# Gate row loaded once and spread by TensorE; biases on SyncE's queue; instruction orders changed

### Which function is being tuned?

```python
x = x + _L0_xattn_ref(_layernorm(x, axis=-1), ctx_2048, mask_BxS2_bk0)
x = x + _L0_ffn_ref(_layernorm(x, axis=-1), Wg, W0a, b0a, W0b, b0b, W1a, b1a, W1b, b1b)
...
scores = softmax(einsum('bsh,eh->bse', x, Wg))
top_expert = argmax(scores)
h0 = gelu(x @ W0a.T + b0a); out0 = h0 @ W0b.T + b0b
h1 = relu(x @ W1a.T + b1a); out1 = h1 @ W1b.T + b1b
return where(top_expert == 0, out0, out1)
```

### Which lines change?

The two gate rows are loaded to one partition, subtracted there, and a product with a row of ones puts the difference on all partitions in PSUM, from where VectorE copies it. The first readout waits for that copy, since it writes the same bank. The loads of the biases go from ScalarE's queue to SyncE's, behind the second ctx load. `ones_f` is one more fill. The lists of all engines but SyncE are put in another order, and the number of filler products goes from 329 to 384. The diff, cut; left out are the semaphores' declarations and the later parts of the lists of GpSimd, ScalarE, VectorE and TensorE, in which steps only change places. Among them on ScalarE: `wi_hi(0)` comes ahead of `centre(9)` and `wi_hi(1)` between `centre(13)` and `centre(14)`, where both had stood between `centre(12)` and `centre(13)`; `wo_hi(0)` and `wo_hi(1)` come on either side of `bend(0, 0)` and `keep_x2t(1)`, where `wo_hi(1)` had stood ahead of `keep_x2t(0)`.

```diff
-        gate_rows = sb("gate_rows", [P, E, D])
+        gate_rows = sb("gate_rows", [1, E, D])
+        gate_row = sb("gate_row", [1, D])
+        ones_f = sb("ones_f", [1, P])
...
+            def load_biases():
+                sp.dma_start(b_in_sb[:, :], b_in).then_inc(b_in_loaded, 16)
+                sp.wait_ge(raw_zero, 1)
+                for i in (0, 32):
+                    sp.dma_start(b_out_raw[i:i + 1], b_out).then_inc(b_out_loaded, 16)
...
             load_ctx(1)
+            load_biases()
             load_ctx_t(2)
...
+                act.wait_ge(bias_ready, 2)
                 act.copy(bias_sel[:, u % 2:u % 2 + 1], act_bias[:, bass.ds(expert, 1)])
                 act.copy(wi_sel[:, u % 2:u % 2 + 1], wi_all[:, bass.ds(expert, 1)].bitcast(F32)).then_inc(wi_chosen, 1)
...
             act.dma_start(mask_u8[:, :], mask.rearrange("h b s -> (h b) s")).then_inc(mask_loaded, 16)
-            act.wait_ge(raw_zero, 1)
-            for i in (0, 32):
-                act.dma_start(b_out_raw[i:i + 1], b_out).then_inc(b_out_loaded, 16)
-            act.dma_start(gate_rows[:, :, :], gate_w.to_broadcast([P, E, D])).then_inc(gate_loaded, 16)
-            act.dma_start(b_in_sb[:, :], b_in).then_inc(b_in_loaded, 16)
+            act.dma_start(gate_rows[:, :, :], gate_w).then_inc(gate_loaded, 16)
             centre(0)
             centre(1)
             keep_xc_t(0)
@@ -576,110 +585,110 @@
             centre(3)
             exps(0)
             exps(1)
+            keep_xc_t(1)
+            keep_probs_t(ATT[0])
+            biases()
             centre(4)
             centre(5)
-            keep_probs_t(ATT[0])
-            keep_xc_t(1)
             centre(6)
-            biases()
-            centre(7)
-            keep_xc_t(2)
             exps(2)
             exps(3)
+            keep_xc_t(2)
+            centre(7)
+            add_square(0)
+            keep_probs_t(ATT[1])
             keep_xc_t(3)
-            keep_probs_t(ATT[1])
             centre(8)
-            add_square(0)
+            add_square(1)
+            wi_hi(0)
             centre(9)
-            add_square(1)
             exps(4)
+            centre(10)
             add_up(ATT[0])
-            centre(10)
             exps(5)
...
             def set_gate():
                 dve.wait_ge(gate_loaded, 16)
-                dve.tensor_tensor(gate_diff[:, :], gate_rows[:, 0], gate_rows[:, 1], ALU.subtract
-                                  ).then_inc(gate_diff_ready, 1)
+                dve.tensor_tensor(gate_row[:, :], gate_rows[:, 0], gate_rows[:, 1], ALU.subtract
+                                  ).then_inc(gate_row_done, 1)
+
+            def keep_gate():
+                dve.wait_ge(gate_spread, 1)
+                dve.tensor_copy(gate_diff[:, :], ps_read[0][:, 0:D]).then_inc(gate_diff_ready, 1)
...
             dve.memset(zeros[:, :], 0.0).then_inc(zeros_ready, 1)
+            dve.memset(ones_f[:, :], 1.0).then_inc(ones_f_ready, 1)
             dve.memset(b_out_raw[:, :, :], 0.0).then_inc(raw_zero, 1)
             dve.memset(batch_of[:, :, :, :], 0.0).then_inc(batch_zero, 1)
             dve.memset(ones_bf[:, :], 1.0).then_inc(ones_ready, 1)
@@ -860,135 +874,136 @@
             dve.memset(act_bias[:, 1], NEG).then_inc(bias_zero, 1)
             first_stats(0)
             first_stats(1)
+            set_penalty()
             first_stats(2)
             first_stats(3)
-            set_penalty()
+            set_gate()
             score_max(ATT[0])
             set_shift(ATT[0])
             first_stats(4)
             first_stats(5)
+            set_scale(ATT[0])
             first_stats(6)
-            set_scale(ATT[0])
-            set_gate()
+            keep_gate()
...
+            def spread_gate():
+                pe.wait_ge(ones_f_ready, 1)
+                pe.wait_ge(gate_row_done, 1)
+                pe.matmul(ps_read[0][:, 0:D], ones_f[:, :], gate_row[:, :], start=True, stop=True).then_inc(gate_spread, 1)
...
+                else:
+                    pe.wait_ge(gate_diff_ready, 1)
...
             turn_xc(0)
             keep_warm(6)
             scores(ATT[0])
+            keep_warm(4)
             pe.wait_ge(xc_t_done, 1)
             turn_xc(1)
-            keep_warm(9)
+            spread_gate()
             turn_probs(ATT[0])
-            keep_warm(9)
+            keep_warm(7)
+            scores(ATT[1])
             readout(ATT[0])
+            keep_warm(20)
             pe.wait_ge(xc_t_done, 2)
             turn_xc(2)
-            scores(ATT[1])
-            keep_warm(25)
+            keep_warm(12)
+            turn_probs(ATT[1])
+            keep_warm(9)
             pe.wait_ge(xc_t_done, 3)
             turn_xc(3)
-            keep_warm(4)
-            turn_probs(ATT[1])
+            keep_warm(3)
+            readout(ATT[1])
+            keep_warm(5)
             pe.wait_ge(xc_t_done, 4)
             rank(ATT[0])
             scores(ATT[2])
-            readout(ATT[1])
-            keep_warm(18)
+            keep_warm(33)
             pe.wait_ge(total_done, 1)
             turn_xc(4)
-            keep_warm(16)
+            keep_warm(28)
             turn_probs(ATT[2])
-            keep_warm(11)
-            readout(ATT[2])
             pe.wait_ge(xc_t_done, 5)
             turn_xc(5)
-            keep_warm(11)
+            keep_warm(15)
+            scores(ATT[3])
+            readout(ATT[2])
+            keep_warm(15)
             pe.wait_ge(xc_t_done, 6)
             rank(ATT[1])
-            scores(ATT[3])
-            keep_warm(32)
+            keep_warm(26)
+            turn_probs(ATT[3])
             pe.wait_ge(total_done, 2)
             turn_xc(6)
-            keep_warm(37)
-            turn_probs(ATT[3])
+            keep_warm(19)
             pe.wait_ge(xc_t_done, 7)
             turn_xc(7)
-            keep_warm(6)
             readout(ATT[3])
+            keep_warm(13)
             pe.wait_ge(xc_t_done, 8)
             rank(ATT[2])
             scores(ATT[4])
-            keep_warm(12)
+            keep_warm(40)
+            turn_probs(ATT[4])
+            keep_warm(8)
             pe.wait_ge(total_done, 3)
             turn_x2n(0)
-            keep_warm(22)
-            first_product(0, 0)
-            keep_warm(10)
-            turn_probs(ATT[4])
-            keep_warm(5)
             readout(ATT[4])
+            keep_warm(28)
             pe.wait_ge(x2t_lo_done, 1)
             rank(ATT[3])
+            first_product(0, 0)
             first_product(0, 1)
-            keep_warm(40)
+            keep_warm(31)
             pe.wait_ge(total_done, 4)
             turn_x2n(1)
-            keep_warm(16)
+            keep_warm(22)
             first_product(1, 0)
             pe.wait_ge(x2t_lo_done, 2)
             turn_x2n(2)
```

More of the change, by code:

```diff
@@ L172, in xattn_ffn @@
         penalty_ready = sem("penalty_ready")
+        ones_f_ready = sem("ones_f_ready")
+        gate_row_done = sem("gate_row_done")
+        gate_spread = sem("gate_spread")
         gate_diff_ready = sem("gate_diff_ready")
@@ L402, in _ @@
             second_scale(ATT[0])
+            scatter(0)
             first_scale(ATT[3])
-            scatter(0)
+            first_scale(ATT[4])
+            scatter(1)
             second_scale(ATT[1])
-            scatter(1)
             scatter(2)
             scatter(3)
-            first_scale(ATT[4])
             second_scale(ATT[2])
-            second_norm(0)
             scatter(4)
@@ L414, in _ @@
             scatter(6)
+            second_norm(0)
             scatter(7)
@@ L431, in _ @@
             send(0, 1)
+            send(1, 0)
+            send(1, 1)
             second_norm(5)
-            send(1, 0)
             second_norm(6)
-            send(1, 1)
+            second_norm(7)
             send(2, 0)
             send(2, 1)
-            second_norm(7)
             send(3, 0)
@@ L578, in _ @@
             exps(1)
+            keep_xc_t(1)
+            keep_probs_t(ATT[0])
+            biases()
             centre(4)
             centre(5)
-            keep_probs_t(ATT[0])
-            keep_xc_t(1)
             centre(6)
-            biases()
-            centre(7)
-            keep_xc_t(2)
             exps(2)
             exps(3)
+            keep_xc_t(2)
+            centre(7)
+            add_square(0)
+            keep_probs_t(ATT[1])
             keep_xc_t(3)
-            keep_probs_t(ATT[1])
             centre(8)
-            add_square(0)
+            add_square(1)
+            wi_hi(0)
             centre(9)
-            add_square(1)
             exps(4)
+            centre(10)
             add_up(ATT[0])
-            centre(10)
             exps(5)
+            centre(11)
+            keep_xc_t(4)
             exps(6)
             exps(7)
-            keep_xc_t(4)
-            centre(11)
+            centre(12)
+            add_square(2)
+            keep_xc_t(5)
             keep_probs_t(ATT[2])
-            add_square(2)
+            centre(13)
+            wi_hi(1)
+            centre(14)
```

(138 more changed lines are left out.)

### Where does the old version spend its time?

The page is one execution under the profiler, slowest core; times in us unless marked ns, Lnnn a source line. Parts: engine busy times, 40 slices in busy tenths (PEclk is TensorE's granted clock), DMA queues, the critical chain, the costliest instruction groups (busy, mean ns, idle before and its releaser), DMA issues.

```text
span 110.9 us, 3110 instructions
## 1 busy us (share of the span) xinstructions
PE 97.0 (87%) x1080; PEld 90.3 (81%) x1080; DVE 72.6 (65%) x219; ACT 77.9 (70%) x189; POOL 58.1 (52%) x79
## 2 busy tenths in 40 slices
PE   3947998988989999978989999989999999999800
PEld 4936787857977986957989999979999999999700
DVE  6414878968896797959699476748196674252710
ACT  0724995998998999796998799779397724565000
POOL 2923030586836775787067774498357117444060
PEclk9996799999999999999999999999999999999995
DMA  1899999997222131532240233512511102202011
GB/s 50 249 264 390 422 378 404 387 368 288 90 54 91 34 116 48 157 136 101 81 114 3 72 125 110 157 45 80 127 64 47 53 0 95 95 6 95 0 47 47
DMA packets 8835, 15.22 MB, mean 137 GB/s; under 512 B 1266, under 2 KB 5362, under 8 KB 8564
## 3 DMA queue, kind: packets, MB, share of 16 engines
q1 hardware_dynamic: 6944, 10.52, 27.7%
q0 software_dynamic: 1536, 4.23, 10.8%
q10 hardware_dynamic: 340, 0.27, 1.7%
HBM read 10.79 MB, written 4.23 MB: 135 GB/s over the span
## 4 chain that ended last, share of the span: by engine, by line
PE 44%; ACT 16%; SPq 11%; DMA 10%; issue 7%; DVE 6%; ACTq 1%; POOLq 1%; POOL 1%; DVEq 0%
DMA x_sb<-x 10%; PE ps_y L1143 7%; PE ps_y L1135 7%; PE ps_y L1137 7%; PE ps_hid L1096 6%; PE ps_hid L1098 6%; PE ps_hid L1102 6%; ACT wi_sel L462 3%; SPq L273 3%; ACT square L499 3%; SPq L270 3%; ACT probs L484 2%; SPq L267 2%; SPq L279 2%; PE ps_turn L1071 2%
## 5 line engine op out<-in xcount | busy, mean ns | idle before, releaser
L1004 PE MATMUL ps_y<-zeros 128*128 128x128 bf16 x329 | 24.2, 234 | 1.7 <-POOL ident L387 1.7
L381 POOL DMA_INDIRECT out<-out_sb,slot_rows x16 | 16.7, 1046 | 15.6 <-DVE out_sb L816 7.9
L1004 PEld LDWEIGHTS ps_y<-zeros 128*128 128x128 bf16 x329 | 22.1, 106 | 2.5 <-DVE zeros L854 1.6
L809 DVE TENSOR_TENSOR hid_lo<-hid,hid_hi 128x512 fp32r<-128x512 f32 x18 | 12.7, 708 | 10.7 <-ACT hid_hi L547 10.2
L367 POOL DMA_INDIRECT routed<-rows,place x16 | 16.4, 1023 | 5.4 <-issue 4.5
L1135 PE MATMUL ps_y<-wo_all,hid_hi 128*128 (+1 forms) x72 | 17.9, 282 | 0.0
L1137 PE MATMUL ps_y<-wo_all,hid_hi 128*128 (+1 forms) x72 | 17.9, 282 | 0.0
L375 POOL TENSOR_SCALAR x2n<-slot_rows 128x256 f32<-128x256 f32 x16 | 10.6, 667 | 9.5 <-DMA slot_rows<-routed 9.4
L547 ACT CAST hid_hi<-hid 128x512 fp32r<-128x512 f32 x18 | 11.2, 623 | 6.1 <-DVE hid L799 3.6
L1096 PE MATMUL ps_hid<-x2t_hi,wi_sel 128*128 128x256 f32 x56 | 14.2, 290 | 0.3 <-DVE hid L799 0.3
L799 DVE SCALAR_TENSOR_TENSOR hid<-ps_hid,bias_sel,curve 128x256 f32<-128x256 f32 x28 | 12.0, 475 | 3.8 <-ACT curve L527 3.6
(11 more groups left out here) (95 smaller groups left out, 194.3 us busy)
## 6 DMA issues: line engine op xcount, KB each, us to landing
slot_rows<-routed SPq DMA_DIRECT2D x8, 260.0 KB, 2.9
x_sb<-x SPq DMA_DIRECT2D x8, 256.0 KB, 8.5
ctx_t_sb<-ctx_t SPq DMA_DIRECT2D x8, 256.0 KB, 7.0
ctx_sb<-ctx SPq DMA_DIRECT2D x8, 256.0 KB, 9.2
wi<-w_in SPq DMA_DIRECT2D x1, 1024.0 KB, 8.8
wo<-w_out SPq DMA_DIRECT2D x1, 1024.0 KB, 12.2
gate_rows<-gate_w ACTq DMA_DIRECT2D x1, 256.0 KB, 6.6
routed<-rows,place POOLq DMA_INDIRECT x16, 2.7
```

Of the source, the lines that this page charges most:

```text
L381: pool.indirect_dma_start(out, bass.IndirectOffsetOnAxis(ap=ids, axis=0), out_sb[:, s % 2, t], None).then_inc(stored[s % 2], 16)
L809: dve.tensor_tensor(hid_lo[:, q], hid[:, q], hid_hi[:, q].bitcast(F32), ALU.subtract).then_inc(hid_lo_done, 1)
L1004: pe.matmul(ps_y[1][:, 0:P], zeros[:, :], zeros[:, :], start=True, stop=True)
```

### How fast was the old version?

| | before |
|---|---|
| time, median of 3 | 114.0 us (113.51 to 114.26) |
| profiled execution, its own time | 112.75 us |
| its span | 110.9 us |
| TensorE busy (share of the span) | 97.0 us (87%) |
| ScalarE busy | 77.9 us (70%) |
| VectorE busy | 72.6 us (65%) |
| GpSimd busy | 58.1 us (52%) |
| DMA packets | 8835, 15.22 MB |

### Did it help?

Run time went up by 3.8%.

| | before | after |
|---|---|---|
| time, median of 4 | 114.13 us (113.51 to 115.6) | 118.54 us (117.72 to 120.36) |
| profiled execution, its own time | 112.75 us | 118.88 us |
| its span | 110.9 us | 116.8 us |
| TensorE busy | 97.0 us | 102.2 us |
| ScalarE busy | 77.9 us | 78.5 us |

The ratio after to before is 1.038, with a 95% interval of 1.028 to 1.048: the change makes the kernel slower by 3.8%. Medians and ranges here can have disturbed executions in them (120.36 us after, 115.6 us before), which every ratio leaves out.

A forecast was written before the change was run, and what follows sets the result against it. Loads were taken to bound the kernel until about 25 us, ScalarE to about 58 us, then TensorE; -0.65 - 0.8 + 0.4 = -1.05 us gave 113.0 us, between 111.6 and 114.5 us in 8 of 10 cases.

The forecast's parts named there:

- The new order should win back about 0.8 us of ScalarE's idle time: ScalarE, 14 to 26 us: a weight split moved ahead and an earlier penalty win back 0.8 of 1.8 us idle.
- The load of 256 KB less makes the last x tiles land 0.65 us earlier: Loads: gate load shrinks from 256.0 KB to 2 KB, at 382 GB/s about 0.65 us less transfer.
- Moving the split of w_out shortens nothing by itself: Weight splits: moving that of w_out, and the second and third choices of weights, gives no gain by itself.
- 55 more fillers mostly fall into waits, 0.4 us: TensorE: 55 more fillers at 60 ns, 3.3 us, mostly in its waits; counted as 0.4 us.
- The strongest way to the other side: Biases behind the ctx loads land at 15 us, ScalarE stands still 1.5 us, no idle time won back: 115.2 us.
- The end moves only as far as the last stage starts earlier or later: Last stage, from about 58 us: TensorE leads, its products are the same in both kernels, so only its start matters.

The follow-up runs named there:

- late lists: Kernel before with the data part, and the new lists only from the second slot's transposes on (6 more fillers): 113.37 us, ratio 0.996.
- new middle lists: Kernel before with the data part, new lists only from the last group's scores to the fillers ahead of the second slot's transposes: 115.66 us, ratio 1.020.
- new early lists: Kernel before with the data part, and the new lists of all engines only up to the last group's scores (31 more fillers): 118.09 us, ratio 1.041.

### Why was the prediction wrong?

I forecast 113.0 us, between 111.6 and 114.5 us, and gave slower by over 1% a chance of 0.17. The kernel took 118.5 us.

**The main cause** is the new order of the lists. With the data part of the change alone (gate row, bias loads) and all lists old the kernel took 112.6 us; with all lists new, and their 55 more fillers, it took 118.5 us. The new lists put steps on the path of the early groups behind work on tiles that are still being loaded, so that the second stage gets its rows late. In the kernel after, the first group's flags come at 17.7 us (15.1 us with the data part alone), the second group's places at 29.9 us (25.5 us), the fourth group's places at 46.2 us (42.6 us), and the normalization of the third slot starts at 53.5 us (49.9 us). Behind that another 2.8 us go before the products of that slot, where its normalization runs beside a split of w_out and TensorE then runs at 0.59 of its clock.

Two parts of the new lists do this each by itself. With the new lists only up to the last group's scores the kernel took 118.1 us; with them only from there to the second slot's transposes it took 115.7 us, a part of it by the way that kernel was made. With them only behind that it took 113.4 us, which is not clear of the noise around 112.6 us. Which of the first two parts weighs more in the full change is not shown: alone they delay the third slot's normalization by 5.8 and 3.3 us, together by 3.6 us, and no kernel had only the first part old. That the late groups are the loss is read from the traces. Bringing ranks, flags and places of two groups forward by hand, with GpSimd's old list and the split moved, gave no gain (118.5 us): TensorE waited 1.9 us for the flags, its clock was 0.79 from 26 to 34 us, and the second group's places came later still, at 31.5 us.

**"The new order should win back about 0.8 us of ScalarE's idle time."** This is the step that failed. I took ScalarE's idle time from 14 to 26 us as the thing the order would fill, and looked at what moves on ScalarE. ScalarE's work in those 12 us fell from 10.24 to 9.85 us. I did not follow the rows of a group through flag, rank, place, scatter and reload. The lists of VectorE, in which `flag(ATT[0])` moved behind `first_stats(9)` and `first_stats(15)` ahead of `gate(3)`, set when those rows come. The new lists cost about 5.4% of the time before in place of giving 0.7%.

**"The load of 256 KB less makes the last x tiles land 0.65 us earlier."** Right in kind, too small in size. With the data part alone the kernel took 112.6 us, 1.6% less than before. The statistics that wait for x near the end start 1.26 us earlier (24.57 to 23.31 us). More comes at the start: the statistics of tiles 2 and 3 start 2.2 us earlier (7.74 to 5.58 us), and the maximum of the first group's scores starts at 7.8 us instead of 10.3 us. The product that spreads the gate row took 0.69 us and the copy 0.39 us.

**"Moving the split of w_out shortens nothing by itself."** It lengthened something. In the kernel after, the split runs beside GpSimd's normalization of the third slot, which takes 2.97 us for the pair instead of 1.14 us; TensorE then pauses 1.5 us and its clock is 0.59 for 4 us. With the split alone moved the ratio to before went from 1.038 to 1.026. With only the late lists new the two do not meet, and the ratio is 0.996 (0.987 to 1.005): the normalization must be late for them to meet. How large its share is stays open between the 1.2% that moving the split gave, with overlapping intervals, and the 2.8 us of the trace.

**"55 more fillers mostly fall into waits, 0.4 us."** A filler still costs 60 ns, and none stands on the chain of waits in the kernel after, which the profile follows back to 44.4 us. With the new lists only up to the last group's scores, which have 31 of the 55, 3.3 us of that chain are fillers (47, of which the old lists have 32 too). Their cost was not measured by itself, so a share of the loss can be theirs. The new lists of the middle stage, with 18 of them, cost 3.6% when used alone (115.7 us), but that kernel also had a split of w_out beside the first slot's normalization, so this isn't the fillers' price.

**The strongest way to the other side**, ScalarE standing 1.5 us for late biases, did not happen: in the kernel after they are issued at 4.76 us and copied at 10.21 us without a wait. The kernel was slower by a way that I had not named.

**"The end moves only as far as the last stage starts earlier or later"** held in the main: the products of the third slot start 5.2 us later, and the span is 5.9 us longer. The losses of the first two stages do not add up (5.6 and 3.6% of the time before, over the data part, against 5.4% for all). One reading, not tested, is that the new middle lists normalize the first slot late in any case: at 39.2 us alone, at 39.9 us with the new early lists alone, and at 40.6 us in the full change.

### What carries over to other kernels?

When lists of steps are reordered, follow one item that the next stage waits for through every engine, and look at each step that now stands behind a wait for later data; idle time of the busiest engine says little about it. Judge the new lists in stages, at points where both orders have done the same work: VectorE's old list put back among new ones took 125.5 us, more than either full set, so such a run measures the mismatch. The losses of stages need not add up either, so also take each new stage out of the full change, which was not done here. And separate the data change from the order change: here the first gave 1.6% and the second took it back more than three times.

### What did the runs show of the hardware?

- Loading 2 KB to one partition and spreading it by a product of 0.69 us and a copy of 0.39 us, in place of a load of 256 KB to 128 partitions, gave 1.6% of this kernel together with the moved bias loads; the two were not separated.
- A GpSimd `tensor_scalar` of 128x256 f32 took 2.03 us beside VectorE subtractions that read two SBUF tensors, where the median is 0.56 us.
- Pauses of TensorE of 1.5 and 2.8 us were each followed by a stretch of 4 us with a mean granted clock of 0.59, and one of 1.9 us (28 us, ranks and flags put forward by hand) by one of 0.57 from 29 to 33 us. Shorter pauses went either way: one of 1.19 us in the kernel after left the clock at 1.00; one of 0.65 us with the new early lists had 0.64 from 10 to 14 us, and one of 0.66 us at the same place with the data part alone had 1.00.
